# Three tiles of the fullest expert ahead of the tile tables, with one weight set for the three

### What does this kernel compute?

```python
x = L0_attn_x                                          # (1, 4096, 256)
x = x + attention(layernorm(x), Qw, Kw, Vw)            # causal softmax(Q K^T / 16) V
h = layernorm(x) @ W_in + b_in                         # (4096, 256)
topv, topi = top_k(softmax(h @ W_gate + b_gate), 2)    # 2 of 8 experts, topv normed to sum 1
mid  = relu(einsum('nd,edh->neh', h, W1) + b1)         # 1024 hidden values
eout = einsum('neh,ehd->ned', mid, W2) + b2
out  = x + einsum('ne,ned->nd', route, eout) @ W_out + b_out
```

### What was edited?

`EARLY` goes from 2 to 3: three tiles of the star are computed before the tables are used. The star is chosen at unit 11, counted from 0 (the twelfth), where its count is at least 768. All three tiles use weight set 1; the tables' first tile is now tile 3, with set 0, and its weights are issued as soon as the tables stand, ahead of its rows and of the wait for all scatters. Each later weight set keeps its distance to the tile that uses it. The diff:

```diff
@@ -163,9 +163,9 @@
 
 
     NTILES = (K2 * S + E * (TS - 1)) // TS
-    EARLY = 2
+    EARLY = 3
     TT = NTILES - EARLY
-    STAR_U = 8
+    STAR_U = 11
     assert K2 * (STAR_U + 1) * 2 * P >= E * EARLY * TS
     ROW = D + 1
     NOWHERE = 1.0e6
@@ -507,6 +507,17 @@
                              pad[:].rearrange("p a d -> p (a d)").unsqueeze(1).to_broadcast([P, E, 2 * ROW]))\
                   .then_inc(padded[u % 2], 16)
 
+            def star_rows(t):
+
+                sp.dma_start(xr[t % 2][:], xs[bass.ds(star_r + t * TS, TS), :].rearrange(
+                    "(a q) d -> q a d", q=P)).then_inc(in_x[t % 2], 16)
+
+            def star_biases(t):
+                sp.dma_start(b1s[t % 2][:], b1d[bass.ds(star_e, 1), :, :].rearrange("a q c -> q (a c)"))\
+                  .then_inc(in_b[t % 2], 16)
+                sp.dma_start(b2s[t % 2][:], b2[bass.ds(star_e, 1), :].partition_broadcast(P).rearrange(
+                    "q a n -> q (a n)")).then_inc(in_b[t % 2], 16)
+
             load_x(0)
             for k, w, arrived in ((0, Qw, qk_w_in), (1, Kw, qk_w_in), (3, Vw, v_w_in), (2, W_in, w_in)):
                 sp.dma_start(wraw[k], w.rearrange("(c p) n -> p c n", p=P)).then_inc(arrived, 16)
@@ -546,19 +557,15 @@
                 elif it[0] == "first_loads":
                     sp.wait_ge(scores_full, chunk0[NT])
                     sp.wait_ge(b1_stored, 16)
-                    for t in range(EARLY):
-                        sp.dma_start(xr[t][:], xs[bass.ds(star_r + t * TS, TS), :].rearrange(
-                            "(a q) d -> q a d", q=P)).then_inc(in_x[t], 16)
+                    for t in range(2):
+                        star_rows(t)
                         if t == 0:
                             sp.dma_start(w1r[1], W1[bass.ds(star_e, 1), :, :].rearrange(
                                 "a (c q) n -> q (a c) n", q=P)).then_inc(in_w1[1], 16)
                             sp.dma_start(w2r[1], W2[bass.ds(star_e, 1), :, :].rearrange(
                                 "a (c q) n -> q (a c) n", q=P)).then_inc(in_w2[1], 16)
-                    for t in range(EARLY):
-                        sp.dma_start(b1s[t][:], b1d[bass.ds(star_e, 1), :, :].rearrange("a q c -> q (a c)"))\
-                          .then_inc(in_b[t], 16)
-                        sp.dma_start(b2s[t][:], b2[bass.ds(star_e, 1), :].partition_broadcast(P).rearrange(
-                            "q a n -> q (a n)")).then_inc(in_b[t], 16)
+                    for t in range(2):
+                        star_biases(t)
                 elif it[0] == "bT":
                     sp.wait_ge(misc_done, job[it] + 1)
                     sp.dma_start(b1d.rearrange("e q c -> q e c"),
@@ -579,34 +586,49 @@
             sp.wait_ge(padded[1 - NH % 2], 16 * (NH - NH // 2))
             sp.wait_ge(pad_tile, 16)
 
+            def load_w1(e, b):
+                sp.dma_start(w1r[b], W1[bass.ds(e, 1), :, :].rearrange("a (c q) n -> q (a c) n", q=P))\
+                  .then_inc(in_w1[b], 16)
+
+            def load_w2(e, b):
+                sp.dma_start(w2r[b], W2[bass.ds(e, 1), :, :].rearrange("a (c q) n -> q (a c) n", q=P))\
+                  .then_inc(in_w2[b], 16)
+
             def load(t, p, first):
 
                 r = sp.snap(sp.value_load(tile_row[0:1, bass.ds(t - EARLY, 1)], min_val=0, max_val=E * REGION))
                 e = sp.snap(sp.value_load(tile_expert[0:1, bass.ds(t - EARLY, 1)], min_val=0, max_val=E - 1))
                 done = t - 1 if first else sp.snap(t - 1)
-                if not first:
-                    q1 = sp.snap(DC * (t - 2))
-                    q2 = sp.snap(HQ * (t - 2))
+                if first:
+                    load_w1(e, 1 - p)
+                    load_w2(e, 1 - p)
+                    for k in range(2, EARLY):
+                        sp.wait_ge(e_out, k - 1)
+                        star_biases(k)
+                    sp.wait_ge(scattered, 16 * K2 * NT)
+                else:
+                    q1 = sp.snap(DC * (t - 3))
+                    q2 = sp.snap(HQ * (t - 3))
                 sp.wait_ge(xt_full, done)
                 sp.wait_ge(idx_done, done)
                 sp.dma_start(xr[p][:], xs[bass.ds(r, TS), :].rearrange("(a q) d -> q a d", q=P))\
                   .then_inc(in_x[p], 16)
                 if not first:
                     sp.wait_ge(w1_lo, q1)
-                sp.dma_start(w1r[p], W1[bass.ds(e, 1), :, :].rearrange("a (c q) n -> q (a c) n", q=P))\
-                  .then_inc(in_w1[p], 16)
-                if not first:
+                    load_w1(e, 1 - p)
                     sp.wait_ge(w2_lo, q2)
-                sp.dma_start(w2r[p], W2[bass.ds(e, 1), :, :].rearrange("a (c q) n -> q (a c) n", q=P))\
-                  .then_inc(in_w2[p], 16)
+                    load_w2(e, 1 - p)
                 sp.wait_ge(e_out, done)
                 sp.dma_start(b1s[p][:], b1d[bass.ds(e, 1), :, :].rearrange("a q c -> q (a c)"))\
                   .then_inc(in_b[p], 16)
                 sp.dma_start(b2s[p][:], b2[bass.ds(e, 1), :].partition_broadcast(P).rearrange(
                     "q a n -> q (a n)")).then_inc(in_b[p], 16)
 
+            for t in range(2, EARLY):
+                sp.wait_ge(xt_full, t - 1)
+                sp.wait_ge(idx_done, t - 1)
+                star_rows(t)
             sp.wait_ge(tables, 1)
-            sp.wait_ge(scattered, 16 * K2 * NT)
             load(EARLY, EARLY % 2, True)
             over_tiles(sp, lambda t, p: load(t, p, False), EARLY + 1)
 
@@ -819,23 +841,24 @@
                 for q in range(HQ if first else 0, HQ):
                     relu(t, p, q)
                     if splits and q < DC and not late:
-                        split_w1(t, 1 - p, q)
+                        split_w1(t - 1, p, q)
                 if not last:
                     rows_hi(t + 1)
                 if late:
                     for c in range(DC):
-                        split_w1(t, 1 - p, c)
+                        split_w1(t - 1, p, c)
                 if splits:
                     for q in range(HQ):
-                        split_w2(t, 1 - p, q)
+                        split_w2(t - 1, p, q)
 
             tile(0, 0, False, False, first=True)
-            tile(1, 1, True, False, True)
-            n = (NTILES - 3) // 2
+            tile(1, 1, False, False)
+            tile(2, 0, True, False, True)
+            n = (NTILES - 4) // 2
             with act.Fori(0, n) as j:
                 for k in range(2):
-                    tile(j * 2 + (k + 2), k, True, False)
-            for t in range(2 + 2 * n, NTILES):
+                    tile(j * 2 + (k + 3), 1 - k, True, False)
+            for t in range(3 + 2 * n, NTILES):
                 tile(t, t % 2, t < NTILES - 1, t == NTILES - 1)
             act.wait_ge(wo_in, 48)
             nc.scalar.copy(wo[0][:], wor[:]).then_inc(wo_hi, 1)
@@ -868,18 +891,18 @@
         def _(pe):
             def quarter(t, p, q, first):
 
-                if not first:
+                if not (first and t == 0):
                     pe.wait_ge(relu_done, t * HQ + (q - 1))
                 elif q >= 2:
                     pe.wait_ge(relu_done, q - 1)
                 if q == 0:
                     pe.wait_ge(xt_lo, t + 1)
-                    pe.wait_ge(w1_lo, DC if first else DC * t)
+                    pe.wait_ge(w1_lo, DC if first else DC * (t - 1))
                 for k in range(2):
                     h = 2 * q + k
                     for c in range(DC):
                         last = mm3(pe, ps_h[q % 2][:, k * TS:(k + 1) * TS],
-                                   [w[:, c, h * P:(h + 1) * P] for w in w1[1 if first else p]],
+                                   [w[:, c, h * P:(h + 1) * P] for w in w1[1 if first else 1 - p]],
                                    [x_[:, c, :] for x_ in xrT], c == 0, c == DC - 1)
                 last.then_inc(hid_full, 1)
 
@@ -1040,17 +1063,17 @@
                 elif kind == "x0t":
                     pe.wait_ge(scores_out, chunk0[NT])
                     rows(0, 0, True)
-            def tile(t, p, first, head, last_tile):
-                wp = 1 if first else p
-                if not first:
+            def tile(t, p, first, head, last_tile, layer1=True):
+                wp = 1 if first else 1 - p
+                if layer1:
                     for q in range(HQ):
-                        quarter(t, p, q, False)
+                        quarter(t, p, q, first)
                 if not last_tile:
                     rows(t + 1, 1 - p, False)
                 for q in range(HQ):
                     pe.wait_ge(mid_lo, t * HQ + (q + 1))
                     if q == 0:
-                        pe.wait_ge(w2_lo, HQ if first else HQ * t)
+                        pe.wait_ge(w2_lo, HQ if first else HQ * (t - 1))
                         if not head:
                             pe.wait_ge(e_out, t - 1)
                     for h in (2 * q, 2 * q + 1):
@@ -1062,13 +1085,14 @@
```

(20 more changed lines are left out.)

### Where does the old version spend its time?

How to read it: one execution, slowest core, us unless ns; L and a number is a source line. 1 busy time by engine, 2 the same in 40 slices (tenths; PEclk the granted TensorE clock), 3 DMA queues, 4 the chain that set the end, 5 groups by cost and what they waited for, 6 DMA issues and landing times.

```text
span 1098.3 us, 20832 instructions
## 1 busy us (share of the span) xinstructions
PE 1056.5 (96%) x6867; PEld 952.3 (87%) x6867; DVE 884.7 (81%) x2346; ACT 546.9 (50%) x1214; POOL 196.5 (18%) x253
## 2 busy tenths in 40 slices
PE   6979999999999999999868999999999999999988
PEld 5868888888888888888767999999999999999967
DVE  4769887778777777776678899999999999999656
ACT  2334344444443444444443666665665665665443
POOL 1001110111110111111111222322322322322200
PEclk9789999999999999999999999999999999999979
DMA  9846433234133131010405676677677667677584
GB/s 311 277 150 201 151 110 114 86 130 134 45 112 107 39 125 40 26 43 30 135 25 195 214 245 236 214 243 241 215 239 242 213 227 254 209 233 252 168 297 164
DMA packets 130244, 183.72 MB, mean 167 GB/s; under 512 B 15039, under 2 KB 94724, under 8 KB 130182
## 3 DMA queue, kind: packets, MB, share of 16 engines
q1 hardware_dynamic: 123366, 166.12, 46.3%
q0 software_dynamic: 6816, 16.83, 4.4%
HBM read 121.62 MB, written 63.12 MB: 168 GB/s over the span
## 4 chain that ended last, share of the span: by engine, by line
PE 86%; DVE 5%; DMA 4%; issue 2%; ACT 1%; SPq 1%; POOL 0%; POOLq 0%; DVEq 0%; ACTq 0%
PE ps_e L1059 12%; PE ps_o L1034 10%; PE ps_e L1061 6%; PE ps_h L39 6%; PE ps_h L40 6%; PE ps_h L41 6%; PE ps_s L39 6%; PE ps_s L41 5%; PE ps_s L40 5%; PE ps_o L1036 5%; PE ps_t L1019 5%; PE ps_m L39 2%; PE ps_m L40 2%; PE ps_m L41 2%; DMA w1r<-in_L_ffn_W_dram 1%
## 5 line engine op out<-in xcount | busy, mean ns | idle before, releaser
L1059 PE MATMUL ps_e<-w,midTh 128*128 128x512 f32 x624 | 225.2, 400 | 4.1 <-DVE midTl L1392 4.1
L736 ACT ACTIVATE mid<-ps_h,b1s 128x256 f32<-128x256 f32 x312 | 131.8, 478 | 173.2 <-PE ps_h L41 169.2
L1061 PE MATMUL ps_e<-w,midTl 128*128 128x256 f32 x624 | 176.9, 283 | 0.0
L703 POOL DMA_INDIRECT expert_rows<-esb,eidx x78 | 103.0, 1321 | 348.8 <-DVE esb L1414 336.2
L1059 PEld LDWEIGHTS ps_e<-w,midTh 128*128 128x128 f32 x624 | 118.1, 189 | 29.9 <-DVE midTl L1392 4.4
L783 ACT ACTIVATE scores<-scores,negm 128x512 f32<-128x512 f32 (+2 forms) x144 | 98.8, 687 | 90.5 <-DVE negm L1256 90.5
L1061 PEld LDWEIGHTS ps_e<-w,midTl 128*128 128x128 f32 x624 | 118.2, 189 | 0.0
L1250 DVE CUSTOM_DVE_ANT_0 scores<-ps_s,causal 128x512 f32<-128x512 f32 (+2 forms) x144 | 92.9, 645 | 30.5 <-PE ps_s L41 20.4
L1392 DVE TENSOR_TENSOR midTl<-mid,midTh 128x512 fp32r<-128x512 f32 x156 | 108.1, 693 | 5.3
L1034 PE MATMUL ps_o<-V,PT0h 128*128 128x512 f32 x272 | 104.6, 417 | 7.2 <-DVE PT0l L1263 7.2
L688 POOL DMA_INDIRECT routed_rows<-trow,slot x64 | 63.7, 995 | 230.2 <-DVE slot L1343 215.9
(11 more groups left out here) (224 smaller groups left out, 2825.3 us busy)
## 6 DMA issues: line engine op xcount, KB each, us to landing
scores<-in_L_ffn_W_dram SPq DMA_DIRECT2D x38, 1024.0 KB, 5.2
routed_rows<-pad SPq DMA_DIRECT2D x17, 2056.0 KB, 10.3
w1r<-in_L_ffn_W_dram SPq DMA_DIRECT2D x19, 1024.0 KB, 5.2
w2r<-in_L_ffn_W_dram SPq DMA_DIRECT2D x19, 1024.0 KB, 7.6
xr<-routed_rows SPq DMA_DIRECT2D x39, 257.0 KB, 2.7
yt<-expert_rows SPq DMA_DIRECT2D x16, 512.0 KB, 5.0
b2s<-in_L_ffn_b_dram SPq DMA_DIRECT2D x39, 128.0 KB
xn<-in_L_attn_x_dram SPq DMA_DIRECT2D x16, 256.0 KB, 3.4
```

The costliest lines, as they stand in the source:

```text
L703: pool.indirect_dma_start(yk, bass.IndirectOffsetOnAxis(ap=eidx[p][:, s:s + 1], axis=0), esb[p][:, s, :], None, bounds_check=K2 * S - 1, o ...
L736: r = nc.scalar.activation(mid[:, h, :], ps_h[q % 2][:, k * TS:(k + 1) * TS], ACT.Relu, bias=b1s[p][:, h:h + 1])
L1059: pe.matmul(ps_e[p][s][:], mh, w2[wp][:, h].rearrange("q k d -> q (k d)"), start=(h == 0), stop=False)
L1061: last = pe.matmul(ps_e[p][s][:, 0:D], ml, w2[wp][:, h, 0, :], start=False, stop=(h == HC - 1))
```

### What were the times without the change?

| what | before |
|---|---|
| median time | 1096.66 us |
| profiled execution: its own time, its span | 1100.15 us, 1098.3 us |
| TensorE matmul busy | 1056.5 us (96%) |
| VectorE busy | 884.7 us (81%) |
| ScalarE busy | 546.9 us (50%) |
| share of TensorE in the chain of work that ended last | 86% |
| granted TensorE clock, mean | 0.98 |
| `w1r` loads from DRAM | 19 of 1024.0 KB, 5.2 us to land (median) |
| `w2r` loads from DRAM | 19 of 1024.0 KB, 7.6 us to land (median) |

### Did it help?

The kernel now needs 0.51% less time.

The changed kernel takes 1090.62 us (median of 14 executions, 1087.86 to 1095.54) against 1096.47 us of the kernel before (14 executions, 1091.33 to 1101.86): a ratio of 0.9949, 95% interval 0.9929 to 0.9969, 5.85 us between the medians.

What follows compares the result with a forecast made beforehand. The prediction took TensorE to bound the kernel from 576 us; 5.78 us of excess less some 0.3 us of friction gave a 5.5 us gain, so 1091.1 us, 8 times in 10 between 1088.8 and 1094.6 us.

Steps and rivals of the forecast that it cites:

- even intervals of 11.78 us: Expert tiles, TensorE bounding from 576 us: once tiles run evenly, the next tile's transposes recur every 11.78 us without waits.
- the only dent: First tile from the tables: late weights hold back ScalarE's ReLU; TensorE stands still 1.16 and 2.05 us in layer 1.
- the excess of 5.78 us: Three tiles from 589.35 to 630.47 us: they take 41.12 us, where three even tiles take 35.34 us.
- the third star tile covers the load: Before the tables' first tile: its weights are wanted 11.78 us later, so nearly all of the 5.78 us goes.
- the second transfer: Weights of the tile after the tables' first, issued at 592.13 us: 9.71 us while two sets share the DMA engines.
- one load fewer: Weight loads: one fewer is worth nothing, since the loads are off the path later on.
- the choice of the star at unit 12: Attention part: the later choice only moves a short chain on VectorE from unit 9 to unit 12.
- The way to a slower end: Star choice stalls unit 12 some 3 us, same stalls return one tile later: about 1100 us; slower by over 0.5%: 0.05.
- keeps the even tiles' distance: Weight set following the tables' first: issued during the third star tile, as far ahead of its use as in even tiles.
- 0.3 us of new friction: Loss set against the excess of 5.78 us: some 0.3 us, leaving a gain of 5.5 us.

### Why was the prediction right, and where a step was off?

The main cause of the 5.85 us that the kernel became faster (1096.47 to 1090.62 us; 5.50 us in a second comparison) is that TensorE no longer waits for late weights in the first tile taken from the tables. Two loads were late there, that tile's own and the next tile's; they held ScalarE up, and TensorE waited 1.16 and 2.05 us for the ReLUs behind them. Three tiles around this place took 40.96 us before and take 35.25 us in the changed kernel's second trace, 5.71 us less. The proof is a kernel that keeps two star tiles (tiles of the fullest expert, computed ahead of the tables) and all weight sets and only issues the weights of that one tile some 20 us earlier: it took 0.9949 of the time before (0.9927 to 0.9972), as the change did (0.9949, 0.9929 to 0.9969).

- That the expert tiles are bound by TensorE, with even intervals of 11.78 us, and that the only dent is at the first tile from the tables: right. Before, the trace shows, besides the two long waits, one of 0.27 us in a later tile; in the changed kernel, run a second time, it shows none from the second tile on.
- That the dent is worth more than its idle time: right, but the excess of 5.78 us was read 0.16 us too large. It took the start of the three tiles from the timeline (589.35 us) and their end from the chain of work (630.47 us), and the timeline has these last transposes at 630.31 us. By the timeline alone the excess over three even tiles (35.34 us) is 5.62 us. TensorE was idle for 3.32 us of it. Some 1.6 us are work at a lower clock: the last twelve matmuls of layer 1 took 2.64 us, where the full clock takes 0.12 us for each, and from the transposes to the second matmul behind them it took 1.11 us instead of 0.67 us. The remaining 0.7 us was not traced.
- That the third star tile covers the load: right, and whatever its order. With the third tile and the old order (rows first, the weights issued at 590.37 us) the weights were still there when ScalarE wanted them at 603.01 us, and the time was 1091.97 us against 1092.34 us for the changed kernel. Being wanted a tile later matters; being issued first made no difference that can be seen.
- That the second transfer was slow because two sets shared the DMA engines: right. This `w1r` load took 9.71 us, with the DMA engines busy for 0.98 of that time, against 5.2 us as the median of all 19. With the first set issued some 20 us earlier, the same load landed within 6.33 us. The Trainium skill, "DMA: Bandwidth & Descriptors", section "Issuing engines are not separate DMA queues", says that DMAs started by ScalarE, the sync engine or GpSimd all run on the same 16 DMA engines and interleave there. The trace agrees for two sets that the sync engine issued: 9.71 us beside the other set, and at most 6.33 us without it.
- That one load fewer is worth nothing: right as far as a comparison can tell, since the kernel with as many weight sets as before gained as much.
- That the choice of the star at unit 12 costs nothing: right. The attention part, between two waits of TensorE near 105 and 540 us, takes 434.28 us before and after; with the later choice alone the kernel took 1096.07 us against 1097.84 us, a ratio of 0.9984 (0.9963 to 1.0004). The way to a slower end that was named, a stall of 3 us there and the same stalls one tile later, did not come.
- That the set which follows the tables' first one "keeps the even tiles' distance": this holds for the first that follows and misses for the second. In the later tiles ScalarE wants nearly every set 7.2 to 7.5 us after its issue. In the changed kernel it wants the first following set 8.1 us after its issue, but the second one only 6.02 us (first trace) and 5.87 us (second trace) after. Such a load takes 5.2 us as a median. In the first trace this one took 6.94 us, and the fifth tile's interval was 12.81 us, 1.03 us too long; in the second trace it landed in time and the interval was 11.74 us. The same short distance stands in the third star tile's trace with the old order (5.89 us) and, one tile earlier, in the trace of two star tiles with the weights earlier (6.00 us). Why the sync engine issues that set so late was not traced.
- That 0.3 us of new friction remains: this term was mis-sized. The fifth tile's wait alone cost 1.03 us in the first trace and nothing in the second. A further difference stands ahead of the three tiles: from the first matmul of layer 2 to the transposes in the next tile, the three traces with three star tiles take 13.80 to 13.86 us, at a granted clock of 0.80 or 0.81, and the three with two star tiles 13.01 to 13.43 us, at 0.83 to 0.87. That is some 0.4 to 0.9 us, behind the same wait of 4.1 us. Whether the change or chance brings the clock back later there was not tried and stays open.

The sum, 5.78 less 0.3 us, gave 5.5 us, near the medians' 5.85 and 5.50 us. That is closer than its terms allow: over the 39 tiles the changed kernel's two traces are 3.71 and 5.21 us shorter than the trace before, and the uncertainty of each comparison of times is some 2 us either way. The cause was right; that the total came so near is partly luck.

### What carries over to other kernels?

Price a dent by the rhythm of an operation that recurs once per tile, not by the idle time in it, and read both ends in the same view: here 3.32 us of idle time cost 5.62 us. Then ask by how much the late data miss and what could cover that: one more tile of work whose data are already there is enough, and so is issuing the load earlier where its address is known before the tables say it, as it is here, because the first tile from the tables is always expert 0's. Where whole times scatter by several microseconds, compare the traces stage by stage; a difference in a stage whose program both kernels share shows how large the scatter is.

### What did the runs show of the hardware?

Two waits of 1.16 and 2.05 us in one tile were followed by a lower TensorE clock. The kernel before, behind these waits (they end at 599.96 and 603.70 us); the columns are the stretch, its length, the busy time of TensorE, its weight loads, VectorE, ScalarE and GpSimd with their instructions, the granted clock of TensorE, the share of the DMA engines and GB/s:

```profile
604.00:607.00 3.00, 3.00 (x16) 3.00 (x16) 2.93 (x6) 1.74 (x5) 1.27 (x2) 0.50 0.48 146
```

The clock of 0.50 is the lower of its two levels, 1.2 GHz of 2.4 GHz. Matmuls of 128x256 took 0.41 us each there, and 0.28 us between the two waits. With the later choice of the star alone, where waits of 0.68, 0.47 and 2.51 us stood in the same tile, the clock was 0.50 behind them too. Single waits of 0.81 us (changed kernel) and 0.87 us (weights earlier) left the clock at 1.00.

How long the low clock lasts differs from one trace to the next, with the same work. These are the first two stretches of 8 us behind the longest wait of the kernel's end (3.8 to 3.9 us), the changed kernel's first trace:

```profile
1046.40:1054.40 8.00, 6.63 (x27) 4.98 (x27) 4.14 (x9) 4.31 (x10) 0.00 (x0) 0.57 1.05 390
1054.40:1062.40 8.00, 8.00 (x56) 6.77 (x56) 6.49 (x13) 4.75 (x12) 0.00 (x0) 1.00 0.89 282
```

and the kernel with the weights earlier, whose end has the same program:

```profile
1043.30:1051.30 8.00, 6.99 (x26) 5.38 (x26) 4.04 (x9) 4.19 (x10) 0.00 (x0) 0.50 1.04 388
1051.30:1059.30 8.00, 8.00 (x33) 6.84 (x33) 3.46 (x8) 2.55 (x6) 0.00 (x0) 0.50 0.68 207
```

In the second stretch one does 56 matmuls at 1.00 and the other 33 at 0.50; behind the last transposes of the tiles the two ends take 76.72 and 80.95 us, 4.23 us apart. The changed kernel's second trace lies between them, with 43 matmuls at 0.73 in the second stretch and 78.76 us. This scatter is nearly as large as the whole gain. The Trainium skill, "TensorE: Matmul & The Clock Gate", section "What's actually happening", says that the number of slow matmuls at a kernel's start differs between runs of one kernel; the traces here show such a difference at a kernel's end (56, 43 and 33 matmuls in the same stretch of 8 us).
